# A two-layer graph transformer on one core: ten edge products to ScalarE, a new order behind the edge stage, split bias rows, another residual and tail

### What is the reference?

```python
xn = _layernorm(x)
x = x + _L0_gnn_ref(xn, edge_index, W, b) + _L0_mix_ref(xn, W_qkv, random_matrix, W_out, b_out)
#   gnn:  adj[src, dst] += 1;  out = adj @ (xn @ W.T + b) / adj.sum(-1)
#   mix:  q' = elu(q @ R) + 1, k' = elu(k @ R) + 1;  z = q' (k'^T v) / (q' sum k' + 1e-6);  out = z @ W_out + b_out
x = x + _L0_ffn_ref(_layernorm(x), ...)          # 8 experts, the best one per token
xn = _layernorm(x)
x = x + _L1_gnn_ref(xn, edge_index, edge_weight, ...) + _L1_mix_ref(xn, ...)   # weighted edges; exp features
x = x + _L1_ffn_ref(_layernorm(x), ...)[0]

def _L1_ffn_ref(x, ...):
    h = _ln(x, ln1_g, ln1_b)
    ...                                             # 64 experts, the best two per token, give moe
    shared = (silu(h @ Ws1 + bs1) @ Ws2 + bs2) * SHARED_SCALE      # 0.25
    hmoe = moe + shared
    f = _ln(hmoe, ffln_g, ffln_b)
    f = silu(f @ Wf1 + bf1) @ Wf2 + bf2
    return x + hmoe + f
```

### What was edited?

Ten of the 34 products of a one-hot row with the weight's rest move from VectorE to ScalarE (ACT_LO), and the mask and the expert selector are made fourteen or fifteen columns later. The edge weights load on another queue, the two ends in one transfer, and eight warm-up products run in place of twelve. Behind the edge stage the projection's cut and the attention norm come ahead of the weight blocks' cuts; the degree goes to another bank; the bias rows are cut into parts; the static block is cut later, with the last norm's gain multiplied into it and its shift into a bias. In the second layer ScalarE makes the residual x + norm from a gain and a shift per token, in place of a norm on VectorE and four additions on GpSimd; a bias row joins the experts' bias product. In the tail the norm's affine step is gone, and the last product, addition and store of a tile work in halves.

```diff
-ACT_LO = ()
+ACT_LO = tuple(range(1, 20, 2))
...
         def _(sp):
-            sp.dma_start(edge_i[:, 0, :], src).then_inc(sem("src_in"), 16)
+            sp.dma_start(edge_i[:, 2, :], edges[:, 2, :]).then_inc(sem("ew_in"), 16)
...
             sp.dma_start(b2s[0:E0, :], b2_0).then_inc(sem("b2_0_in"), 16)
-            sp.dma_start(b2s[64:P, :], wf2).then_inc(sem("wf2_in"), 16)
+            sp.dma_start(b2s[E1:E1 + 1, :], rows1[3:4, :]).then_inc(sem("shared_in"), 16)
...
                     sp.dma_start(b2s[0:E1, :], b2_1).then_inc(sem("b2_1_in"), 16)
-                    sp.wait_ge(sem("base1"), 2 * NT)
-                    sp.dma_start(rows[:, 0:2, :], rows1[3:5, :].partition_broadcast(P)).then_inc(sem("rows2_in"), 16)
+                    sp.wait_ge(sem("wf2_zero"), 1)
+                    sp.dma_start(wf2s[64:P, :], wf2).then_inc(sem("wf2_in"), 16)
+                    sp.dma_start(wf2s[0:1, :], rows1[4:5, :]).then_inc(sem("wf2_in"), 16)
...
                     load(steady + k, lap)
-            for tt in range(NT):
-                sp.wait_ge(sem("y_done"), nth("y_done", tt + 1))
-                sp.dma_start(out[tt * P:(tt + 1) * P, :], xs[:, tt, :]).then_inc(sem("stored"), 16)
-            sp.wait_ge(sem("stored"), 16 * NT)
+            sp.wait_ge(sem("y_done"), 2)
+            sp.dma_start(out[0:P, :], xs[:, 0, :]).then_inc(sem("stored"), 16)
+            for h in range(2):
+                a = slice(h * 256, (h + 1) * 256)
+                sp.wait_ge(sem("y_done"), 3 + h)
+                sp.dma_start(out[P:2 * P, a], xs[:, 1, a]).then_inc(sem("stored"), 16)
+            sp.wait_ge(sem("stored"), 16 * 3)
...
                       allow_small_or_imprecise_dtypes=True).then_inc(sem("experts_made"), 1)
+            pool.memset(wf2s[0:64, :], 0.0).then_inc(sem("wf2_zero"), 1)
...
-            def base2():
-                pool.wait_ge(sem("rows2_in"), 16)
-                for tt in range(NT):
-                    pool.wait_ge(sem("ln3_xn"), nth("ln3_xn", tt + 1))
-                    pool.tensor_tensor(base[:, tt, :], xs[:, tt, :], fa[:, tt * D:(tt + 1) * D],
-                                       ALU.add).then_inc(sem("base2"), 1)
-                for tt in range(NT):
-                    pool.wait_ge(sem("base2"), tt + 1)
-                    pool.tensor_tensor(base[:, tt, :], base[:, tt, :], rows[:, ROW_F2, :],
-                                       ALU.add).then_inc(sem("base2"), 1)
-
...
             rsqrt("ln3")
-            base2()
+            pool.wait_ge(sem("ffn1_act_lo"), 2 * GROUPS)
+            pool.memset(fb[0:64, 0:T], 1.0).then_inc(sem("f2_ones"), 1)
...
-            for _ in range(12):
+            for _ in range(8):
...
                 ins.then_inc(sem("z_done"), 1)
-            pe.wait_ge(sem("pr_b_lo"), nth("pr_b_lo", 1))
             pe.wait_ge(sem("ones_made"), 1)
+            pe.wait_ge(sem("adj_lo"), nth("adj_lo", 2))
...
                     a = slice(tt * P, (tt + 1) * P)
-                    pe.matmul(bank[7][:, 2 * tt:2 * tt + 2], adj_hi[:, h, a], ones[:, 0:2], start=(h == 0), stop=False)
-                    ins = pe.matmul(bank[7][:, 2 * tt:2 * tt + 2], adj_lo[:, h, a], ones[:, 0:2], start=False,
+                    pe.matmul(bank[3][:, 384 + 2 * tt:386 + 2 * tt], adj_hi[:, h, a], ones[:, 0:2], start=(h == 0), stop=False)
+                    ins = pe.matmul(bank[3][:, 384 + 2 * tt:386 + 2 * tt], adj_lo[:, h, a], ones[:, 0:2], start=False,
...
             ins.then_inc(sem("deg_done"), 1)
+            pe.wait_ge(sem("pr_b_lo"), nth("pr_b_lo", 1))
...
             weights_ready(pe, OUT0)
-            pe.wait_ge(sem("rows0_in"), 16)
-            for tt in range(NT):
-                pe.matmul(bank[2 + tt][:, :], f32(ones[0:2, :]), rows[0:2, ROW_V1, :], start=True, stop=False)
+            pe.wait_ge(sem("rows_lo"), nth("rows_lo", 1))
+            for tt in range(NT):
+                pe.matmul(bank[2 + tt][:, :], ones[0:2, :], wide_hi[0:2, 1024:1024 + D], start=True, stop=False)
+                pe.matmul(bank[2 + tt][:, :], ones[0:2, :], wide_lo[0:2, 1024:1024 + D], start=False, stop=False)
...
                 if g:
-                    pe.wait_ge(sem(f"{tag}_scaled"), at(nth(f"{tag}_scaled", 2 * g - 2), lap, BODY))
+                    pe.wait_ge(sem(f"{tag}_act_lo"), at(nth(f"{tag}_act_lo", 2 * g - 2), lap, BODY))
...
                 pe.wait_ge(sem(b2_in), 16)
+                pe.wait_ge(sem("shared_in"), 16)
...
+            pe.wait_ge(sem("cols_in"), 16)
+            pe.wait_ge(sem(f"raw_in{RAW_STATIC % RAWS}"), nth(f"raw_in{RAW_STATIC % RAWS}", 16 * (RAW_STATIC // RAWS + 1)))
             keep_clock(9, 0, adj_hi[:, 0, :])
-            for tt in range(NT):
-                turn("ln1", tt)
-            keep_clock(3, 0, adj_hi[:, 0, :])
+            turn("ln1", 0)
+            for kt in range(KT):
+                a = slice(ST_RF + kt * P, ST_RF + (kt + 1) * P)
+                ins = pe.matmul(bank[4][:, 0:1], raw[:, RAW_STATIC % RAWS, a], colsb[:, COL_FF_B + kt:COL_FF_B + kt + 1],
+                                start=(kt == 0), stop=(kt == KT - 1))
+            ins.then_inc(sem("shift_done"), 1)
+            turn("ln1", 1)
...
                         down("ffn1", FFN1 + n, g, lap)
-            last_down("ffn1", BLOCKS - 1, GROUPS - 1, "b2_1_in", E1)
-            turn("ln5", 0, True)
-            keep_clock(10, 0, st_hi[:, :])
-            turn("ln5", 1, True)
-            for tt in range(NT):
-
-                router_and_f("f1_done", 2 + tt, tt * P, (tt + 1) * P, "ln5", tt + 1)
-            pe.wait_ge(sem("wf2_in"), 16)
-            for tt in range(NT):
+            last_down("ffn1", BLOCKS - 1, GROUPS - 1, "b2_1_in", E1 + 1)
+            turn("ln5", 0)
+            def f2(b, tt, c0, c1):
                 pe.wait_ge(sem("f1_silu"), tt + 1)
-                pe.matmul(bank[6 + tt][:, :], fb[64:P, tt * P:(tt + 1) * P], b2s[64:P, :], start=True,
+                pe.matmul(bank[b][:, 0:c1 - c0], fb[:, tt * P:(tt + 1) * P], wf2s[:, c0:c1], start=True,
                           stop=True).then_inc(sem("f2_done"), 1)
+
+            halves_of = ((0, D // 2), (D // 2, D))
+            pe.wait_ge(sem("base3"), 1)
+            keep_clock(4, 0, st_hi[:, :])
+            router_and_f("f1_done", 2, 0, P, "ln5", 1)
+            turn("ln5", 1)
+            pe.wait_ge(sem("wf2_in"), 32)
+            pe.wait_ge(sem("f2_ones"), 1)
+            f2(4, 0, *halves_of[0])
+            router_and_f("f1_done", 2, P, 2 * P, "ln5", 2)
+            f2(3, 0, *halves_of[1])
+            f2(5, 1, *halves_of[0])
+            f2(0, 1, *halves_of[1])
...
         def _(act):
-            act.dma_start(edge_i[:, 1, :], dst).then_inc(sem("dst_in"), 16)
-            act.dma_start(ewf[:, :], ew).then_inc(sem("ew_in"), 16)
+            act.dma_start(edge_i[:, 0:2, :], edges[:, 0:2, :]).then_inc(sem("ends_in"), 16)
...
                 r = RAW_STATIC
-                act.wait_ge(sem(f"raw_in{r % RAWS}"), nth(f"raw_in{r % RAWS}", 16 * (r // RAWS + 1)))
+                act.wait_ge(sem("static_scaled"), 1)
...
                     high("v", values(v_hi, tt), halves(bank[4 + tt]), "v_done", tt + 1)
+                if j == 30:
+                    high("rows", wide_hi[0:2, 1024:1024 + D], rows[0:2, ROW_V1, :], "rows0_in", 16)
...
             high("kv", wide_hi[:, 0:2 * ZW], fb[:, 0:2 * ZW], "ksums", 2)
+            high("pr_b", pr_hi[:, D:2 * D], bank[7][:, :], "g_b_done", 1)
             high_block(3)
-            high("pr_b", pr_hi[:, D:2 * D], bank[7][:, :], "g_b_done", 1)
+            for tt in range(NT):
+                high_turned("z", v_hi, tt)
             high_block(4)
-            for tt in range(NT):
-                high_turned("z", v_hi, tt)
             high_block(5)
-            high_static()
...
                     if g:
-                        act.wait_ge(sem(f"{tag}_scaled"), at(nth(f"{tag}_scaled", 2 * g - 1 + j), lap, BODY))
+                        act.wait_ge(sem(f"{tag}_act_lo"), at(nth(f"{tag}_act_lo", 2 * g - 1 + j), lap, BODY))
...
             hidden("ffn0", ACT.Relu, 0, COL_B1_0)
+            high_static()
...
             for tt in range(NT):
+                act.wait_ge(sem("shift"), tt + 1)
+                act.activation(base[:, tt, :], xs[:, tt, :], ACT.Identity, scale=gain[:, tt:tt + 1],
+                               bias=shift[:, tt:tt + 1]).then_inc(sem("base2"), 1)
+            for tt in range(NT):
...
                                accum_out=wk[:, tt, 1:2]).then_inc(sem("sum1"), 1)
-            act.wait_ge(sem("base2"), 2)
-
...
             for tt in range(NT):
-                affine_high("ln5", COL_FF_G, COL_FF_B, tt)
-            for tt in range(NT):
                 a = slice(tt * P, (tt + 1) * P)
+                high_turned("ln5", xT_hi, tt)
                 act.wait_ge(sem("f1_done"), tt + 1)
-                act.activation(fb[64:P, a], bank[2 + tt][64:P, a], ACT.Silu,
+                act.wait_ge(sem("f1_bias"), 1)
```

(108 more changed lines are left out.)

### What did one profiled run look like?

How to read it: one execution, slowest core, us unless ns; L and a number is a source line. 1 busy time by engine, 2 the same in 40 slices (tenths; PEclk the granted TensorE clock), 3 DMA queues, 4 the chain that set the end, 5 groups by cost and what they waited for, 6 DMA issues and landing times.

```text
span 285.8 us, 4381 instructions
## 1 busy us (share of the span) xinstructions
PE 271.0 (95%) x1633; PEld 233.4 (82%) x1633; DVE 218.0 (76%) x410; ACT 127.7 (45%) x182; POOL 22.5 (8%) x32
## 2 busy tenths in 40 slices
PE   7999899989899879999999979999999999999995
PEld 7899888866796669987869959898898998988572
DVE  6999999777668697849479999965865767645273
ACT  4375747456433144666153633354435533512031
POOL 3100000000100107000027200000000000000010
PEclk9999999999999999999999979999999999999998
DMA  6896230403400449404201245964444740000001
GB/s 185 325 346 252 112 149 0 149 17 140 175 2 0 147 162 338 181 2 178 116 3 57 89 148 186 374 252 181 186 156 156 271 151 0 0 0 0 0 0 73
DMA packets 6898, 37.59 MB, mean 132 GB/s; under 512 B 1626, under 2 KB 1626, under 8 KB 2660
## 3 DMA queue, kind: packets, MB, share of 16 engines
q1 hardware_dynamic: 6596, 37.37, 35.8%
q10 hardware_dynamic: 288, 0.03, 0.1%
HBM read 36.88 MB, written 0.52 MB: 131 GB/s over the span
## 4 chain that ended last, share of the span: by engine, by line
PE 69%; DVE 24%; ACT 3%; issue 2%; DMA 1%; POOL 1%; ACTq 0%; DVEq 0%; POOLq 0%
PE bank L384 18%; PE bank L385 18%; PE bank L386 18%; DVE w_lo L1038 5%; PE bank L452 3%; DVE bnst L1013 2%; PE bank L391 2%; PE bank L451 2%; PE bank L427 2%; PE bank L620 1%; DVE xT_lo L1030 1%; DMA ewf<-ew 1%; PE bank L419 1%; PE bank L402 1%; PE bank L393 1%
## 5 line engine op out<-in xcount | busy, mean ns | idle before, releaser
L1038 DVE TENSOR_TENSOR w_lo<-raw,w_hi 128x2048 fp32r<-128x2048 f32 x30 | 68.2, 2288 | 14.4 <-ACT w_hi L838 14.4
L838 ACT ACTIVATE w_hi<-raw 128x2048 fp32r<-128x2048 f32 x30 | 57.4, 1912 | 35.9 <-PE bank L386 24.6
L384 PE MATMUL bank<-xT_hi,w_hi 128*128 128x256 f32 x204 | 58.7, 288 | 1.6 <-DVE w_lo L1038 1.6
L385 PE MATMUL bank<-xT_lo,w_hi 128*128 128x256 f32 x204 | 57.6, 282 | 0.0
L386 PE MATMUL bank<-xT_hi,w_lo 128*128 128x256 f32 x204 | 57.6, 282 | 0.0
L384 PEld LDWEIGHTS bank<-xT_hi,w_hi 128*128 128x128 f32 x204 | 39.0, 191 | 2.7 <-DVE w_lo L1038 2.0
L385 PEld LDWEIGHTS bank<-xT_lo,w_hi 128*128 128x128 f32 x204 | 39.0, 191 | 0.3
L386 PEld LDWEIGHTS bank<-xT_hi,w_lo 128*128 128x128 f32 x204 | 38.9, 191 | 0.0
L384 PE MATMUL bank<-w_hi,wide_hi 128*128 128x512 f32 x88 | 35.9, 408 | 1.8 <-DVE w_lo L1038 1.8
L385 PE MATMUL bank<-w_lo,wide_hi 128*128 128x512 f32 x88 | 35.5, 403 | 0.0
L386 PE MATMUL bank<-w_hi,wide_lo 128*128 128x512 f32 x88 | 35.4, 402 | 0.0
(11 more groups left out here) (294 smaller groups left out, 535.4 us busy)
## 6 DMA issues: line engine op xcount, KB each, us to landing
raw<-stream SPq DMA_DIRECT2D x33, 1024.0 KB, 4.9
rows<-rows SPq DMA_DIRECT2D x2, 512.0 KB, 7.6
xs<-x SPq DMA_DIRECT2D x2, 256.0 KB, 3.3
out<-xs SPq DMA_DIRECT2D x2, 256.0 KB, 2.0
rows<-rows SPq DMA_DIRECT2D x1, 256.0 KB, 3.7
b2s<-wf SPq DMA_DIRECT2D x1, 128.0 KB, 11.3
b2s<-b SPq DMA_DIRECT2D x1, 128.0 KB, 7.6
small_raw<-small SPq DMA_DIRECT2D x1, 48.0 KB, 3.2
```

The source lines that it names most:

```text
L384: pe.matmul(o, a_hi, b_hi, start=first, stop=False)
L385: pe.matmul(o, a_hi, b_lo, start=False, stop=False)
L838: act.activation(w_hi[i % SLOTS][:, :], raw[:, r % RAWS, :], ACT.Copy).then_inc(sem("hi_cut"), 1)
L1038: dve.tensor_tensor(w_lo[i % SLOTS][:, :], raw[:, raw_index(i) % RAWS, :], f32(w_hi[i % SLOTS][:, :]), ALU.subtract).then_inc(sem("raw_use ...
```

### What were the times without the change?

| | |
|---|---|
| time, median of 3 runs | 287.96 us (287.47 to 290.74) |
| profiled execution, its own time | 287.84 us |
| its span | 285.8 us |
| TensorE (PE) busy | 271.0 us, 95% |
| VectorE (DVE) busy | 218.0 us, 76% |
| ScalarE (ACT) busy | 127.7 us, 45% |
| GpSimd (POOL) busy | 22.5 us, 8% |
| mean granted TensorE clock | 0.99 |
| chain that ended last | PE 69%, DVE 24%, ACT 3% |

### What happened to the run time?

Change in run time: -2.7%.

The changed kernel takes 281.31 us (median of 4 runs, 280.04 to 281.59) where the kernel before takes 287.9 us on the same chip: the ratio is 0.9732, with a 95% interval of 0.9695 to 0.9768. That is 2.7% faster. The profiled execution took 281.52 us, its span is 279.7 us, and TensorE's mean granted clock is 0.988.

The account below looks back on a forecast made before the run. TensorE, busy for 95% of the span, was taken as the bound, so time counts only where it waits or loses work. Four terms, 1.9, 2.9, 1.7 and 2.3 us, sum to 8.8 us: 279.2 us, range 275.5 to 283.5.

Parts of the forecast that it names:

- way to no gain: Across stages: ScalarE's ten extra products hold up the edge columns, weight rests hold the residual; 8 us lost again, 287.5 us.
- Edge stage: Edge columns up to the key product: VectorE relieved by some 4 us, TensorE gains idle time and an earlier start; 1.9 us.
- The feared case: Edge stage: ScalarE's ten extra products of about 0.5 us each hold up the edge columns.
- New order behind the edges: Projection ends some 3.5 us sooner, weight rests give back about one: 2.4 us, plus 0.5 us for dropped clock keeping; 2.9 us.
- Second layer's experts: First down product's 1.77 us wait: VectorE there over 3 us earlier without GpSimd's adds and two scalings; 1.7 us.
- Tail: Second tile at the end: loses row addition, affine step and about half of last product, addition and store; 2.3 us.

### Why was the prediction right in sum, and where its terms were wrong?

The changed kernel takes 281.31 us where the kernel before takes 287.9. A time of 279.2 us was forecast, in a range of 275.5 to 283.5. The direction and the range held, and 6.1 us of span were gained where 8.8 were forecast. That the sum came this close is in part luck: one term missed by 4.1 us, and 1.8 us were gained elsewhere that weren't counted. (The forecast's way to no gain, 8 us lost again from 279.2, adds up to 287.2 us and not to the 287.5 that it names.)

The main cause of the gain is that VectorE no longer holds TensorE at the start of the second layer's experts. With the residual (two norms on VectorE, additions on GpSimd) and the separate scaling put back, and the clock held elsewhere, the kernel took 281.70 us in place of 278.66: 3.0 us, of which 2.5 us arise in this stage by the traces and 0.6 us behind a weight transfer long before it. Next comes the tail with 2.2 us and the edge stage with 1.6 us, both read from the traces alone. Why it isn't more is a fall of TensorE's clock that the new order brought: with six filler products (their result is read by nobody) in the idle time ahead of a turn (the transposition of a normed tile on TensorE) the changed kernel took 278.66 us in place of 281.31, 2.65 us less.

The terms are judged by the lead: how much earlier the changed kernel starts the same instruction than the kernel before, in the two profiled executions. A weight rest is VectorE's subtraction for one weight block, 2.2 us.

- **Edge stage: 1.9 us were forecast, 1.6 came.** The reasoning was that VectorE would be relieved by some 4 us and that TensorE could use only its 0.80 us of idle and an earlier start. The first edge product starts at 5.46 in place of 6.84 us, the key product at 28.03 in place of 29.53 us with no idle ahead of it, and TensorE then shows no idle up to 70 us. The earlier start was counted as about 1.4 us; 0.5 us of it is lost at once, since the first four edge products take 1.42 us (5.46 to 6.88 us) in place of 0.92 us. Whether the shorter warm-up is the reason was not tested. The feared case, ScalarE holding the edge columns up, didn't come: ScalarE is busy for 13.32 of the 15 us from 15 to 30 us while TensorE is busy in all of them.
- **New order behind the edges: 2.9 us were forecast, and 1.2 us of what the edge stage gave were lost.** This is the term that failed. Up to the start of the output projection the mechanism was right: the lead grew from 1.58 to 4.80 us, 3.2 us, where some 3.5 were forecast; the split bias rows take 1.13 us (62.81 to 63.94 us) in place of 1.91. Then two steps went wrong. The two weight rests ahead of the residual were said to cost about 1 us; they hold it for 1.65 us, as the run with one of them moved behind the norms shows (first residual at 67.01 in place of 68.66 us). And the three fillers behind the second turn were counted as 0.5 us saved, with nothing set against it for the clock. In their place stand an idle of 1.50 us ahead of the turn, where the kernel before has 0.88 us, and one-column products ahead of the idle; the granted clock falls from 1.00 to 0.50 at 75 us and comes back at 82 us. The logits took 3.42 us, against 1.91 us with the clock held. Of 3.16 us of lead 0.41 us was left at the residual behind the first experts; with the clock held by six fillers it was 3.48 us, so the fall cost 3.1 us in these executions. With the clock held the dropped fillers are worth what was counted: from the second turn to the first up product the lead grows by 0.63 us, from 3.18 to 3.81. That the three fillers were gone was not the reason for the fall: with them back in their old place the clock fell all the same, and the kernel took 282.42 us. The two wrong steps may be one. With one weight rest moved the second norm was ready 0.02 us after the one-column products ended (73.06 and 73.04 us), so by estimate the long idle time would not have come without the wait for the rests; no run without fillers shows it. The Trainium skill, page "TensorE: Matmul & The Clock Gate", section "What's actually happening", describes a gate that is set by how busy the engine has been lately, with two levels. The trace agrees with the two levels, 1.00 and 0.50; here the lower one came behind 1.50 us of idle and thin products.
- **Second layer's experts: 1.7 us were forecast, 2.7 came (0.41 to 3.10 us of lead).** The wait of 1.77 us for the weight rest went away, as forecast. What was left out is what followed it in the kernel before: the clock fell behind that wait, and products of 512 columns took up to 0.63 us in place of 0.39 until 171 us. Against that the next up product of the changed kernel now waits 0.75 us for its own rest. The stated reason, GpSimd's additions and the two scalings, lacks the two norms on VectorE and holds only for the sum. With four additions on GpSimd put back alone VectorE took 1.55 us longer on the way to its weight rest, about the 1.49 us that it has to spare; TensorE still waited for nothing, and the time stayed at 281.32 us. With the whole residual back 0.44 us of wait were seen and 0.5 us of time; with the scalings as well 1.36 and 1.64 us of wait and 2.5 us in this stage. The scalings alone were not put back. The Trainium skill, page "SBUF — State Buffer", section "Who interferes with whom", says that VectorE and GpSimd share a pair of ports which, when both need it, one of them holds for a whole instruction. The trace fits that: a cast on VectorE that takes 0.17 us in the changed kernel takes 0.70 us beside GpSimd's additions in the kernel before.

```profile
156.12 0.70 DVE L1205 CAST topf<-topi 128x2 f32<-128x2 uint32 x1
```

- **Tail: 2.3 us were forecast, 2.2 came.** The row addition and the affine step are gone, and the last product, addition and store work in halves. No run takes these apart.
- **Not in the forecast: 0.8 us between the up product and the last down block, about 0.6 us of it at the experts' bias product.** From its start to the second weight product behind it it is 1.39 us with 64 rows before (265.62 to 267.01) and 1.10 us with the bias row added, 65 rows, after (262.42 to 263.52), and it stands twice on the path. No run shows the other 0.2 us.

### What carries over to other kernels?

A filler that keeps the clock up belongs into the idle time itself: six products ahead of the wait saved 2.65 us, and three of the same kind behind it saved nothing. A saving is carried to the end only if no later stage is held by something else; here a lead of 4.8 us shrank to 0.4 us within 30 us, so take the lead at a row of instructions that both kernels have, stage by stage. And a wait on a relieved engine is a sum against a slack: four additions on GpSimd alone changed nothing, the whole residual cost 0.5 us, and with the scalings on top it was 2.5 us or more.

### What did the runs show of the hardware that was not expected?

- A fall of the clock came behind 1.50 us of idle in the changed kernel and behind 1.77 us in the kernel before; behind visible waits of 1.36 and 1.64 us in the run with the residual and scaling put back it did not come. The idle alone doesn't tell.
- The runs in which the clock fell scatter: 280.04 to 281.59 us for the changed kernel and 280.85 to 283.76 us with three fillers behind the turn, with mean granted clocks from 0.982 to 0.994. With the clock held by six fillers the runs lie between 278.45 and 278.86 us.
- A full-precision product over 65 rows, among products over 128 rows, took 0.29 us less of TensorE's time than one over 64 rows. In the kernel before TensorE's weight loads show 0.37 us of idle ahead of it and 0.76 us behind it; in the changed kernel there is none ahead, and 0.24 us ahead of each of the next two loads. The two were seen in two kernels that differ in more than this; no run has the row count alone changed.

The two weight-load rows of the 64-row product in the kernel before:

```profile
265.62 0.29 PEld L620 LDWEIGHTS bank<-b2s,blockmask 64*128 64x128 f32 x2 [0.37 <-issue]
266.68 0.19 PEld L384 LDWEIGHTS bank<-w_hi,wide_hi 128*128 128x128 f32 x1 [0.76 <-issue]
```

and of the 65-row product in the changed kernel:

```profile
262.19 0.42 PEld L621 LDWEIGHTS bank<-b2s,blockmask 65*128 65x128 f32 x2
262.86 0.19 PEld L382 LDWEIGHTS bank<-w_hi,wide_hi 128*128 128x128 f32 x1 [0.24 <-issue]
```
